# Cross attention with exact top-k, then a switched feed-forward layer: the judging step moved between two halves, a value product ahead of the flags, and the masks of a group split two and two

### Which function is being tuned?

```python
def _L0_xattn_ref(q, k, v, Wq, bq, Wk, bk, Wv, bv, Wo, bo):
    ...
    scores = jnp.einsum('bhqd,bhkd->bhqk', Q, K) / math.sqrt(d_k)
    topk = max(1, int(TOPK_FACTOR * Lk))
    topk_scores, topk_idx = jax.lax.top_k(scores, topk)
    sm = jax.nn.softmax(topk_scores, axis=-1)
    ...
    attn = jnp.zeros_like(scores).at[b_idx, h_idx, q_idx, topk_idx].set(sm)
    ctx = jnp.einsum('bhqk,bhkd->bhqd', attn, V)
    ...
x = x + _L0_xattn_ref(_layernorm(x), ctx_1024, ctx_1024, ...)
x = x + _L0_ffn_ref(_layernorm(x), ...)   # 8 experts, argmax routing, GELU, norm
```

### What was edited?

The order of calls in the loop, and who makes mask 1 of a group. POOL runs `judge(g - 1)` between the two halves of `third_step(g)`, no longer behind `highest(g)`. PE runs `values_of(s - 4, 1)` ahead of `marks(s - 3)`, and `scores(s, 0)` right behind `marks(s - 3)` instead of at the end of the turn before. `ND` gives DVE two masks of a group instead of one in groups 0 to 28, so that mask 1 moves from ACT to DVE, right behind mask 0. What is computed stays the same.

```diff
-ND = [1] * (NG - 3) + [G] * 3
+ND = [2] * (NG - 3) + [G] * 3
...
                 third_step(g, 0)
+                if g >= 1:
+                    judge(g - 1)
                 third_step(g, 1)
                 highest(g)
-                if g >= 1:
-                    judge(g - 1)
...
                 if s >= 4:
                     copy_parts(s - 4, 1)
-                mask(s - 3, 1)
                 count(s - 1, 1, 0)
...
             scores(2, 3)
-            scores(3, 0)
 
             for s in range(3, NG):
-                marks(s - 3)
                 if s >= 4:
                     values_of(s - 4, 1)
+                marks(s - 3)
+                scores(s, 0)
                 exps(s - 3, 0, 3)
...
                 add_parts(s - 3, 0)
-                if s + 1 < NG:
-                    scores(s + 1, 0)
...
                 cuts(s - 3)
                 mask(s - 3, 0)
+                mask(s - 3, 1)
                 evict(s, 0)
```

### What does the profiler show before the change?

How to read it: one execution, slowest core, us unless ns; L and a number is a source line. 1 busy time by engine, 2 the same in 40 slices (tenths; PEclk the granted TensorE clock), 3 DMA queues, 4 the chain that set the end, 5 groups by cost and what they waited for, 6 DMA issues and landing times.

```text
span 1348.2 us, 21251 instructions
## 1 busy us (share of the span) xinstructions
PE 886.7 (66%) x6008; PEld 557.3 (41%) x6008; DVE 1068.1 (79%) x3227; ACT 1018.8 (76%) x1484; POOL 560.6 (42%) x1540
## 2 busy tenths in 40 slices
PE   6764466676666666667666666666666566586897
PEld 5542233343333343334433433334333333354576
DVE  4577788888888888888888888888888888978223
ACT  1563688888888889998888888888888888861410
POOL 3342444444444444444444444444444444454102
PEclk8677566656666666665666565656666666566899
DMA  5352111111111111111111011111111111210000
GB/s 174 103 155 39 46 17 17 13 13 18 17 17 17 17 18 17 17 17 17 17 17 17 10 17 18 17 15 12 17 18 17 17 18 17 65 18 9 7 1 16
DMA packets 74046, 37.35 MB, mean 28 GB/s; under 512 B 44661, under 2 KB 67242, under 8 KB 73906
## 3 DMA queue, kind: packets, MB, share of 16 engines
q1 hardware_dynamic: 73906, 35.81, 14.0%
HBM read 27.92 MB, written 7.87 MB: 27 GB/s over the span
## 4 chain that ended last, share of the span: by engine, by line
issue 48%; POOLq 20%; POOL 19%; PE 7%; DVE 3%; ACT 1%; DMA 1%; DVEq 1%; SPq 0%; ACTq 0%
POOL trial L606 8%; POOLq L585 4%; PE ps L1236 3%; POOLq L597 2%; POOLq L643 2%; POOL reach L648 2%; POOLq L636 2%; POOL trial L634 1%; POOL gain L619 1%; POOLq L645 1%; POOLq L631 1%; POOLq L626 1%; POOLq L629 1%; PE ps L1060 1%; POOLq L612 1%
## 5 line engine op out<-in xcount | busy, mean ns | idle before, releaser
L841 ACT ACTIVATE signs<-arena,trial 128x1601 int8<-128x1601 f32 x384 | 624.9, 1633 | 15.3 <-DVE arena L1740 13.8
L1104 PE MATMUL ps<-qst,kst 74*128 74x256 bf16 (+1 forms) x832 | 307.5, 378 | 144.5 <-ACT drop L864 117.5
L1107 PE MATMUL ps<-ident_b,drop 128*128 128x128 bf16 (+1 forms) x1664 | 311.6, 289 | 0.0
L1547 DVE MAX8 cand<-y 128x8 f32<-128x228 f32 (+1 forms) x896 | 279.8, 383 | 11.9 <-issue 0.9
L1740 DVE TENSOR_SCALAR_CACHE_REDUCE arena<-ps,shift 128x1601 f32<-128x1601 f32 x128 | 241.1, 1883 | 39.4 <-PE ps L1158 31.7
L854 ACT ACTIVATE arena<-ps 128x512 f32<-128x512 f32 (+1 forms) x448 | 224.9, 569 | 44.7 <-PE ps L1107 44.5
L1541 DVE SCALAR_TENSOR_TENSOR y<-arena,reach 128x1601 f32<-128x1601 f32 x128 | 241.3, 1885 | 4.6
L1107 PEld LDWEIGHTS ps<-ident_b,drop 128*128 128x128 bf16 (+1 forms) x1664 | 224.5, 135 | 42.9
L1158 PE MATMUL ps<-kst,qst 72*128 72x512 bf16 (+1 forms) x512 | 169.0, 475 | 61.8 <-DVE arena L1740 47.4
L1104 PEld LDWEIGHTS ps<-qst,kst 74*128 74x128 bf16 (+1 forms) x832 | 110.8, 133 | 203.9 <-issue 110.5
L1122 PE MATMUL ps<-arena,V_all 128*9 128x256 f32 (+1 forms) x1664 | 190.5, 543 | 0.0
(11 more groups left out here) (217 smaller groups left out, 1160.1 us busy)
## 6 DMA issues: line engine op xcount, KB each, us to landing
kst<-k_parts SPq DMA_DIRECT2D x192, 75.0 KB
k_parts<-arena SPq DMA_DIRECT2D x12, 400.2 KB, 3.3
arena<-in_ctxT SPq DMA_DIRECT2D x4, 800.5 KB, 6.3
arena<-in_ctx SPq DMA_DIRECT2D x4, 768.0 KB
qst<-q_parts SPq DMA_DIRECT2D x192, 12.0 KB
qst<-tops SPq DMA_DIRECT2D x128, 0.5 KB
q_parts<-drop SPq DMA_DIRECT2D x27, 64.0 KB, 1.6
V_all<-in_W SPq DMA_DIRECT2D x1, 1536.0 KB
```

What stands on the lines that cost most here:

```text
L841: act.activation(signs[:, k, :], S_at(g, k), ACT.Sign, bias=trial[:, col(t)], scale=-1.0, accum_out=sgn[r % 2][:, col(t)]).then_inc(s_cnt[ ...
L1104: pe.matmul(ps_x(x)[0:m, q:q + L], kst[0:3 * PART + 2, n % HR, c * P:c * P + m], qst[0:3 * PART + 2, n % HR, :], start=True, stop=False)
L1107: mm = pe.matmul(ps_x(x)[0:m, q + t * P:q + t * P + P], drop[h * QT + t][:, c * P:c * P + m], ident_b[:], start=False, stop=(t == QT - 1))
L1547: dve.max(cand[:, k, 8 * i:8 * i + 8], y[k % 2][:, i * SEG:e])
```

### How fast was the old version?

| what | value |
|---|---|
| time of 3 runs | 1346.28, 1356.32, 1356.86 us (median 1356.32) |
| the profiled execution's own time | 1350.09 us |
| its span, first to last instruction | 1348.2 us |
| mean granted TensorE clock | 0.646 of full speed |
| busy: DVE, ACT, PE, POOL | 1068.1, 1018.8, 886.7, 560.6 us |

### What was expected?

DVE and its waits were taken to bound the loop: 35.52 - 2.41 - 0.85 + 1.05 = 33.31 us a turn, 62 us saved over 28 turns; 1288 or 1294 by baseline, forecast 1291 us, range 1280 to 1322.

### What happened to the run time?

Faster: a run takes 5.4% less time than it did.

The changed kernel takes 1279.65 us (median of 4 runs, 1275.63 to 1283.38) against 1354.13 us of the kernel before on the same chip: ratio 0.946 with the interval 0.941 to 0.951. The profiled execution has a span of 1279.3 us, 68.9 less than before.

A forecast was written before the change was run, and what follows sets the result against it.

The forecast's parts named there:

- Judge, values, marks, fetch: Loop turn: judge ends at 2.75, marks at 3.55, `reach` at 3.8, before DVE's fetch at 4.15; 2.41 us wait goes.
- the sign of being right: ACT in the loop: some 2.5 to 3.5 us a turn of waiting in front of a count, for POOL's first trial.
- The two waits: DVE in the loop: waits at the flags' fetch, 2.41 us a turn, and at evictions for PE's scores, 0.85, both go.
- The bound that nothing can gain beyond the two waits: DVE in the loop: without its flag and score waits, no gap belonging to other engines remains to be gained.
- Mask 1 on DVE: DVE in the loop: the added mask costs 1.05 us a turn, all of it on DVE's path.
- The sum: Loop: a turn goes from 35.52 to 33.31 us, saving 2.21 us, or 62 us over 28 turns.
- taken as even: Loop's first and last turn: each pays a mask and loses part of a wait, so no net gain.
- The rivals: Eviction 1 still waits, 0.09; POOL delays DVE, 0.06; wait moves to `reach`, 0.06; nothing gained, 0.05; slower, 0.04.
- The seams: POOL's waiting instructions hold DVE's select and masks: 0.68 us a turn, 19 us, giving 1310 us; chance 0.06.
- Its other direction: Shared SBUF ports: DVE's masks wait out a whole POOL instruction, 0.34 us at two places a turn, 19 us together.
- the eviction's wait: DVE's eviction 1: scores ready by 13.4, DVE there at 14.3, so 0.85 us a turn goes, with 0.9 to spare.
- the eviction's scores said to come early behind the mask on DVE: PE in the loop: exps start behind DVE's mask 1 at 8.5, so eviction 1's scores are ready by 13.4.

The follow-up runs named there:

- judge_alone: Kernel before with only POOL's judge moved between the halves of third_step; PE's order and masks as before: 1253.74 us, ratio 0.929.
- two_orders: Changed kernel with mask 1 back on ACT, so one mask on DVE; judging and PE's order as changed: 1253.80 us, ratio 0.928.
- judge_mask: Changed kernel with PE's order put back as before; judging early, two masks on DVE: 1279.91 us, ratio 0.948.
- three_masks: Changed kernel with mask 2 moved to DVE as well, three there and one on ACT: 1307.83 us, ratio 0.968.
- J: Part of the change: judge between the halves of third_step; by itself against the kernel before 1253.74 us, ratio 0.929.
- V: Part of the change: value products ahead of the marks, scores of tile 0 behind them; by itself against the kernel before 1317.87 us, ratio 0.976.
- M: Part of the change: mask 1 moved from ACT to DVE; by itself against the kernel before 1312.46 us, ratio 0.970.
- no_mask: Changed kernel with all four masks of groups 0 to 28 on ACT, none on DVE: 1295.03 us, ratio 0.959.
- highest_later: Changed kernel with POOL's highest moved behind first_step of the next turn: 1280.24 us, ratio 0.948.

### Why the prediction came out as it did

The direction held, and so did the mechanism of the change as a whole: the flags come before DVE asks for them, and its list sets the turn. The time lies 11 us below the 1291 and 0.4 us below the low end of the range, because the sum saved too little: the mask was entered too dear and the waits a little too cheap. The part that each change plays was also not as reckoned; that comes at the end of this section.

*Judge, values, marks, fetch.* As written: judge right behind order, split by the select, flags and `reach` there before DVE asks. The size was off in our favour: the held instruction ended with the select and only one more followed, so judge ended at 2.3, not 2.75, and the first trial reached ACT at 7.4, not 8.7 to 9.7. ACT's wait for it is 2.2 us a turn, where 2.5 to 3.5 was named as the sign of being right.

*The two waits*, 2.41 + 0.85 = 3.26 us: the term is mis-sized by little. judge_alone, which removes just these, shortens a turn by 3.36. A row's idle time starts at the end of the record before it; without a wait DVE starts the next instruction before that end (fetch at 607.58, candidates to 607.67), so a wait can give back a little more than its idle time. The bound that nothing can gain beyond the two waits was passed by this 0.10 us.

*Mask 1 on DVE*, 1.05 us: mis-sized. The change less two_orders is 0.80 us a turn, judge_mask less judge_alone 0.73, three_masks less the change 1.02. In the turn shown, first mask to eviction takes 1.96 us where one mask took 1.09, so the second added 0.87. From select 2 to that eviction it is, as the mean of 28 turns, 2.98 us with one mask (judge_alone), 3.83 with two (the change) and 4.80 with three: each mask adds less than its record's 1.05. Why a turn grew by still less, 0.73 to 0.80, with the second mask is not shown.

*The sum.* 2.21 us a turn was forecast and 2.63 measured; over the 27 turns that is 59.8 and 71.0 us, and this is nearly the whole miss. Outside them the first turn gained 1.6 us (42.34 for 43.92), taken as even, the steps from the stretch to the last fetch gained 1.4, and 0.1 was lost ahead of the loop. These make 73.9 us; the medians of the runs differ by 74.5. The two profiles differ by only 68.9, since from the last fetch of flags to the end of the span it was 92.4 us in the profile before and 97.4 after. These 5.0 us need not belong to the change: the profiles of all nine experiments have 95.7 to 97.4 us there, eight of them 97.3 or more, whatever part they hold, and the one profile of the kernel before, of an execution 6.2 us quicker than the median then, may be the odd one. The difference lies between the masks there and a late product. Two stretches of the kernel before, from its masks to that product and on to the end:

```profile
1257.20:1288.50 31.30, 27.87 (x220) 18.85 (x219) 6.02 (x8) 12.45 (x25) 4.14 (x6) 0.89 0.03 8
1288.50:1348.20 59.70, 50.58 (x274) 41.79 (x274) 19.90 (x60) 6.26 (x18) 10.08 (x32) 0.95 0.03 9
```

and the same two of the changed kernel:

```profile
1183.33:1219.60 36.27, 32.91 (x222) 21.96 (x222) 6.02 (x7) 12.50 (x25) 4.15 (x6) 0.78 0.02 7
1219.60:1279.30 59.70, 50.58 (x274) 41.79 (x274) 19.89 (x60) 6.26 (x18) 10.07 (x32) 0.96 0.03 10
```

The second stretch is equal to the hundredth; the first has the same work to within three records, at a granted clock of 0.78 instead of 0.89, a mean over time at both levels, 1.2 and 2.4 GHz. In the turn that ends with the last fetch, just ahead of it, PE was busy for 25.24 of 34.69 us before and 23.44 of 33.96 after. Why the clock was lower there was not tried and stays open.

*The rivals.* None came. The seams: the 54 masks mean 1061 ns beside 1050 before, while POOL's instructions waited at them in the turn shown; 11 ns on 54 masks is 0.6 us in all. So here the rule of the Trainium skill, "SBUF — State Buffer", section "SBUF: two separate sides", shows on one side: POOL waits out DVE's instruction (L588, 1.61 us for 0.20), and DVE is hardly delayed. Its other direction would have cost 19 us by the prediction's working. Behind the loop of the changed kernel both directions may be at work: four masks take 6.43 us there (at 1150.30) beside POOL's instructions of 1.2 to 1.7 us, and 3.94 us (at 1107.70) beside its small ones.

*What the prediction did not see* is how the gain divides. It reckoned the whole change as one sum and asked of each part only whether its price was covered. The mask was entered as a cost and the eviction's wait as a gain beside it, with the eviction's scores said to come early behind the mask on DVE; judge_alone shows that early flags remove both waits without it. With J done, V is worth nothing (1253.7 and 1253.8; 1279.9 and 1279.7) and M costs 26 us. The fastest kernels here are the two with J and without M, and J alone is the smaller change.

### What carries over to other kernels?

When several engines wait in turn, look for the one event that all the waits stand behind, and move that first: the parts of a change that shorten the way to it stop being worth anything once it is early, and what they cost stays. After such a step price every other part anew against the engine that binds then; here that engine was DVE, and the mask, which gave 39 us alone while the flags were late, cost 26 us afterwards. Take the price of an added instruction from start to start of its neighbours, not from the length of its record.

### What did the runs show of the hardware that was not expected?

In the turn shown, the one POOL instruction that came upon a running select was held to the select's end and then completed (1.65 us, ending 0.06 us behind the select). Of judge's ten instructions it alone was held; the last took 0.20 us beside the MAX8 that follow the select. Behind select and two masks in a row highest's last instruction and four trials took 4.4 us instead of some 1.5 (estimated from 0.20 us for that instruction in the kernel before and 1.28 for four trials in no_mask).

Idle time of ACT of 2 to 4 us a turn was found at four places, copy_parts, `cut`, the exps and the trial. Between the changed kernel, judge_mask and highest_later it moved while the time stayed within 0.1%. A wait that moves while the time stays is slack.
